# Gathered items in twos between single mixer products, VectorE's additions spread over its chains, keys and mixed rows in one bank and one transfer

## The edit

Softmax tiles: the product for queries, keys and mixed rows is split into one for queries (three banks in turn) and one for keys and mixed rows (512 columns in one bank, two in turn). ScalarE scales keys and mixed rows in one step into one buffer, and one transfer stores them; the key stage loads them with one transfer a group. VectorE takes the queries' part alone, and one addition follows each step of its chain. TensorE takes items in twos: before the queries' product, before the other, and after it. Key groups take 10 items in place of 9.

Pair loop: 22 items a pair. `up` takes two items after each second block, `down` two after each fourth, so that each has 8 among its products; six follow around `turn_z` and `turn_q`, and `turn_q` of the next pair but one stands at the end of the lap. On VectorE `back` moves to the start of the next lap, `front` gets its mean and variance from `bn_aggr`, and has 8 additions between its steps (`paced`, `sparse`). The output bias is added to M (divided by the number of heads), not to each pair.

```diff
@@ -191,8 +191,7 @@
     xT_d = dram("xT_d", (NT * P, C))
     gt_d = dram("gt_d", (NT * P, C))
     q_d = dram("q_d", (NT * P, C))
-    k_d = dram("k_d", (NT * P, C))
-    xm_d = dram("xm_d", (NT * P, C))
+    kx_d = dram("kx_d", (NT * P, QK))
     chunk_d = dram("chunk_d", (WIDTH, P), I32)
     owner_d = dram("owner_d", (WIDTH, 1), I32)
     etile_d = dram("etile_d", (P, 1), I32)
@@ -267,8 +266,9 @@
             groups = sb("groups", [P, 30 * C])
             slots = lambda at, n, width: cut(groups, at * C, n * width).rearrange("p (s c) -> p s c", s=n)
             xn, xT, xTq, W12 = slots(0, 4, C), slots(4, 4, C), slots(8, 4, C), slots(12, KC, C)
-            lg, q, xm = slots(14, 2, QK), slots(18, 2, C), slots(20, 2, C)
-            xg, xg2 = (cut(groups, n * 14 * C, 14 * C).rearrange("p (b t c) -> p b t c", b=2, t=7) for n in range(2))
+            lg, q, kx = slots(14, 2, C), slots(16, 2, C), slots(18, 2, QK)
+            kxg = cut(groups, 0, 28 * C).rearrange("p (b t a c) -> p b t a c", b=2, t=7, a=2)
+            xg, xg2 = kxg[:, :, :, 0, :], kxg[:, :, :, 1, :]
             qx, xr, xp, h = (cut(groups, n * 4 * C, 4 * C).rearrange("p (s t c) -> p s t c", s=2, t=2) for n in range(4))
             z2, qT, z2T = (cut(groups, (16 + 2 * n) * C, 2 * C).rearrange("p (k c) -> p k c", k=2) for n in range(3))
             hT = cut(groups, 22 * C, HB * C).rearrange("p (j c) -> p j c", j=HB)
...
@@ -403,6 +405,8 @@
 
 
             turn_bank = lambda n: bank[4 + n % 2 * 3]
+            q_bank = lambda n: bank[3 + n % 3][:, 0:C]
+            kx_bank = lambda n: bank[6 + n % 2][:]
             item_bank = lambda i: bank[i // 2 % 3][:, i % 2 * C:i % 2 * C + C]
             up_bank = lambda n, j: bank[5 + (n * HB + j) % 3]
 
@@ -421,9 +425,9 @@
             assert sum(after_cols.values()) + sum(after_rows.values()) == NT
 
 
-            PER_SOFT = (3, 3)
-            PER_K = 9
-            PER_PAIR = (4, 4, 4, 9)
+            PER_SOFT = 6
+            PER_K = 10
+            PER_UP, PER_FRONT, PER_TURN = 8, 8, 6
 
             def sign_of(k, b):
                 if k <= 13:
...
@@ -515,9 +520,7 @@
                 for n in range(NT):
                     s = n % 2
                     sp.wait_ge(kx_ready, n + 1)
-                    sp.dma_start(rows_of(k_d, n), lg[:, s, C:QK]).then_inc(kx_out[s], 16)
-                    sp.wait_ge(xm_ready, n + 1)
-                    sp.dma_start(rows_of(xm_d, n), xm[:, s]).then_inc(xm_out[s], 16)
+                    sp.dma_start(rows_of(kx_d, n), kx[:, s]).then_inc(kx_out[s], 16)
                     if n + 4 < NT:
                         load_x(n + 4)
                     if n:
@@ -525,15 +528,14 @@
                 store_q(NT - 1)
                 for s, n in ((0, PAIRS + 1), (1, PAIRS)):
                     sp.wait_ge(kx_out[s], 16 * n)
-                    sp.wait_ge(xm_out[s], 16 * n)
                     sp.wait_ge(q_out[s], 16 * n)
 
                 for g in range(NG):
                     if g >= 2:
                         sp.wait_ge(kv_mm, g - 1)
                         sp.wait_ge(k_sum, g - 1)
-                    for to, d in ((xg, k_d), (xg2, xm_d)):
-                        sp.dma_start(to[:, g % 2], d.rearrange("(g t p) c -> g p t c", p=P, t=7)[g]).then_inc(kx_in[g % 2], 16)
+                    sp.dma_start(kxg[:, g % 2].rearrange("p t a c -> p t (a c)"),
+                                 kx_d.rearrange("(g t p) c -> g p t c", p=P, t=7)[g]).then_inc(kx_in[g % 2], 16)
 
 
                 def load_pair(n):
@@ -717,36 +719,39 @@
                 spread = lambda a: a.unsqueeze(2).broadcast_to([P, HEADS, HD])
                 link(v.memset(kmax[:], -3.0e38))
 
+                def spaced(ins):
+                    ch.tick(ins)
+                    gather(1)
+                    ch.settle()
+
                 def soft(n):
                     s, used = n % 2, LAST if n == NT - 1 else P
                     qn, qp = by_head(q[:, s]), by_head(q[:, 1 - s])
-                    v.wait_ge(qkx_mm, n + 1)
-                    at_least(v, kx_out[s], 16 * (n // 2))
-                    link(v.scalar_tensor_tensor(lg[:, s], bank[4 + s][:], rz[:, n:n + 1], RBb[:], ALU.mult, ALU.add))
-                    v.sem_inc(kx_ready, 1)
-                    ch.tick(v.tensor_reduce(mx[:], by_head(lg[:, s, 0:C]), AX, ALU.max))
+                    v.wait_ge(q_mm, n + 1)
+                    at_least(v, q_shift, n - 1)
+                    ch.tick(v.scalar_tensor_tensor(lg[:, s], q_bank(n), rz[:, n:n + 1], RBb[:, 0:C], ALU.mult, ALU.add))
+                    gather(1)
+                    ch.settle()
+                    v.sem_inc(q_taken, 1)
+                    ch.tick(v.tensor_reduce(mx[:], by_head(lg[:, s]), AX, ALU.max))
+                    gather(1)
+                    ch.settle()
+                    at_least(v, q_out[s], 16 * (n // 2))
+                    v.tensor_tensor(qn, by_head(lg[:, s]), spread(mx[:]), ALU.subtract).then_inc(q_shift, 1)
+                    gather(1)
                     if n:
                         v.wait_ge(q_exp, n)
-                        ch.tick(v.tensor_reduce(sx[:], qp, AX, ALU.add))
-                        ch.settle(1)
-                    else:
-                        ch.settle()
-                    at_least(v, q_out[s], 16 * (n // 2))
-                    v.tensor_tensor(qn, by_head(lg[:, s, 0:C]), spread(mx[:]), ALU.subtract).then_inc(q_shift, 1)
-                    if n:
-                        ch.settle()
-                        ch.tick(v.reciprocal(sx[:], sx[:]))
-                    gather(PER_SOFT[0])
-                    if n:
-                        ch.settle()
+                        spaced(v.tensor_reduce(sx[:], qp, AX, ALU.add))
+                        spaced(v.reciprocal(sx[:], sx[:]))
                         v.tensor_tensor(qp, qp, spread(sx[:]), ALU.mult).then_inc(q_ready, 1)
-                        v.wait_ge(q_ready, n)
-                    v.wait_ge(q_shift, n + 1)
-                    link(v.tensor_tensor(kmax[0:used, :], kmax[0:used, :], lg[0:used, s, C:QK], ALU.max))
-                    gather(PER_SOFT[1])
+                    gather(1 if n else 3)
+                    v.wait_ge(kx_ready, n + 1)
+                    at_least(v, k_seen, n)
+                    v.tensor_tensor(kmax[0:used, :], kmax[0:used, :], kx[0:used, s, 0:C], ALU.max).then_inc(k_seen, 1)
 
                 for n in range(NT):
                     soft(n)
+                v.wait_ge(k_seen, NT)
                 v.sem_inc(kmax_done, 1)
                 v.wait_ge(q_exp, NT)
                 final_q = by_head(q[:, (NT - 1) % 2])
@@ -767,7 +772,7 @@
                 gather(4)
 
                 def shift_k(g):
-                    v.wait_ge(kx_in[g % 2], 32 * (g // 2 + 1))
+                    v.wait_ge(kx_in[g % 2], 16 * (g // 2 + 1))
                     v.tensor_tensor(xg[:, g % 2], xg[:, g % 2], kmax_b[:].unsqueeze(1).broadcast_to([P, 7, C]),
                                     ALU.subtract).then_inc(k_sub, 1)
 
@@ -799,38 +804,57 @@
                 v.sem_inc(kv_ready, 1)
                 v.wait_ge(M_mm, 1)
                 for m in range(KC):
-                    link(v.tensor_scalar(M[:, m, :], bank[4][:, m * C:m * C + C], rden[:, m:m + 1], None, ALU.mult))
+                    link(v.scalar_tensor_tensor(M[:, m, :], bank[4][:, m * C:m * C + C], rden[:, m:m + 1], bob[:], ALU.mult, ALU.add))
                 v.sem_inc(M_ready, 1)
 
 
                 flat = lambda a: a.rearrange("p t c -> p (t c)")
 
-                def front(n, between):
+                def front(n, items):
                     s, nt = n % 2, nt_of(n)
                     hs = h[:, s, 0:nt]
+                    until = done + items
+
+                    def paced(ins):
+                        ch.tick(ins)
+                        gather(min(1, until - done))
+                        ch.settle()
+
                     v.wait_ge(h_mm, n + 1)
                     v.wait_ge(pair_in[s], 48 * (n // 2 + 1))
-                    link(v.tensor_tensor(flat(hs), bank[4][:, 0:nt * C], flat(xr[:, s, 0:nt]), ALU.add))
-                    v.sem_inc(h_taken, 1)
-                    link(v.tensor_tensor(hs, hs, bob[:].unsqueeze(1).broadcast_to([P, nt, C]), ALU.add))
+                    v.tensor_tensor(flat(hs), bank[4][:, 0:nt * C], flat(xr[:, s, 0:nt]), ALU.add).then_inc(h_taken, 1)
+                    v.wait_ge(h_taken, n + 1)
                     for t in range(2):
-                        link(v.bn_stats(pst[:, t, :], h[:, s, t % nt, :]))
-                    mean_var(v, link, pst, pm[:], pv[:], pa[:])
-                    gather(between)
-                    link(v.tensor_scalar(pa[:], pv[:], LN_EPS, None, ALU.add))
-                    rsqrt(v, link, pr[:], pa[:], pb[:])
+                        paced(v.bn_stats(pst[:, t, :], h[:, s, t % nt, :]))
+                    for t in range(2):
+                        ch.tick(v.bn_aggr(pmv[:, t, :], pst[:, t, :]))
+                    ch.settle()
```

(132 more changed lines are left out.)

## The computation

```python
xn = _layernorm(x, axis=-1)
x = x + gnn(xn, src, dst) + mix(xn[None])[0]
x = x + ffn(_layernorm(x, axis=-1)[None])[0]

def gnn(x, edge_row, edge_col):                  # called with (src, dst)
    agg = jax.ops.segment_sum(x[edge_col], edge_row, num_segments=N_NODES)
    return ((agg + x) @ W1 + b1) @ W2 + b2

def mix(fx):                                     # 8 heads of 32
    h = linear_no_attn(layernorm(fx, ln1_w, ln1_b)) + fx
    y = layernorm(h, ln2_w, ln2_b)
    return gelu(y @ W1.T + b1) @ W2.T + b2 + h   # 256 to 1024 to 256

def linear_no_attn(x):
    x_mid = x @ Wx.T + bx                        # then split into heads
    q = softmax(x_mid @ Wq.T, axis=-1)           # over the 32 features of a head
    k = softmax(x_mid @ Wk.T, axis=-2)           # over all nodes
    v = x_mid @ Wv.T
    return (q @ (k.T @ v)) joined over heads @ Wo.T + bo

def ffn(x):                                      # 8 experts, the best 2 of each token
    ...
```

## Where the time went without the edit

| | |
|---|---|
| time, median of 3 runs | 2498.79 us (2497.26 to 2502.26) |
| the profiled execution's own time | 2502.48 us |
| its span | 2500.6 us |
| PE busy | 2016.6 us (81%) |
| DVE busy | 1805.3 us (72%) |
| POOL busy | 1306.1 us (52%) |
| ACT busy | 761.6 us (30%) |
| gathers (L479 POOL) | x880, 898.6 us, mean 1021 ns |
| item products (L1126 PE) | x1760, 470.7 us |
| item additions (L710 DVE) | x880, 368.5 us, mean 419 ns |

### One profiled run, no edit

The page is one execution under the profiler, slowest core; times in us unless marked ns, Lnnn a source line. Parts: engine busy times, 40 slices in busy tenths (PEclk is TensorE's granted clock), DMA queues, the critical chain, the costliest instruction groups (busy, mean ns, idle before and its releaser), DMA issues. The chain is left out here.

```text
span 2500.6 us, 37522 instructions
## 1 busy us (share of the span) xinstructions
PE 2016.6 (81%) x11060; PEld 1729.6 (69%) x11060; DVE 1805.3 (72%) x3550; ACT 761.6 (30%) x1591; POOL 1306.1 (52%) x1134
## 2 busy tenths in 40 slices
PE   4556377777756688888888898885599999999997
PEld 2445244444445577777777777785599999999997
DVE  9677566666666566666666666664789999999996
ACT  1334000001001111111111111115066666666664
POOL 0000377677767366666666666620055556655563
PEclk9787698988978799988999998975999999999999
DMA  5233155555557233333333333342278888888884
GB/s 183 86 108 108 57 161 163 154 153 157 153 179 222 85 109 112 109 113 107 111 111 102 107 107 114 101 131 82 101 220 235 235 228 225 236 235 230 225 233 93
DMA packets 261058, 374.06 MB, mean 150 GB/s; under 512 B 37865, under 2 KB 214126, under 8 KB 260943
## 3 DMA queue, kind: packets, MB, share of 16 engines
q1 hardware_dynamic: 192084, 222.96, 28.0%
q0 software_dynamic: 64096, 145.69, 22.6%
q10 hardware_dynamic: 4762, 4.06, 0.5%
HBM read 305.54 MB, written 67.05 MB: 149 GB/s over the span
## 5 line engine op out<-in xcount | busy, mean ns | idle before, releaser
L479 POOL DMA_INDIRECT b_arena<-gt_d,b_idx x880 | 898.6, 1021 | 456.4 <-issue 238.8
L710 DVE TENSOR_TENSOR g_acc<-g_acc,b_bank 128x256 f32 x880 | 368.5, 419 | 409.0 <-PE b_bank L1126 296.8
L1126 PE MATMUL b_bank<-b_arena,b_hot 128*128 128x256 f32 x1760 | 470.7, 411 | 144.3 <-DVE g_acc L710 129.2
L1126 PEld LDWEIGHTS b_bank<-b_arena,b_hot 128*128 128x128 f32 x1760 | 347.9, 203 | 231.7 <-issue 95.0
L1654 PE MATMUL b_bank<-b_part 128*128 128x256 f32 x2688 | 334.4, 284 | 3.7 <-DVE b_part L1750 3.7
L1620 POOL DMA_INDIRECT out<-b_yw,r_slot_row x112 | 205.6, 1835 | 249.4 <-DVE b_yw L1746 232.3
L1654 PEld LDWEIGHTS b_bank<-b_part 128*128 128x128 f32 x2688 | 329.1, 193 | 4.0 <-issue 4.0
L1707 ACT ACTIVATE b_hT<-b_bank,w_vec 128x256 f32<-128x256 f32 x448 | 225.2, 503 | 205.6 <-PE b_bank L1654 204.0
L1668 PE MATMUL b_bank<-b_w_hi,b_part 128*128 128x256 f32 x896 | 257.9, 288 | 0.0
L1668 PE MATMUL b_bank<-b_w_lo,b_part 128*128 128x256 f32 x896 | 253.3, 283 | 0.0
L1668 PE MATMUL b_bank<-b_w_hi,b_h_lo 128*128 128x256 f32 x896 | 253.2, 283 | 0.0
(11 more groups left out here) (299 smaller groups left out, 2947.8 us busy)
## 6 DMA issues: line engine op xcount, KB each, us to landing
w_E<-in_ffn_W SPq DMA_DIRECT2D x112, 1024.0 KB, 6.6
b_arena<-gt_d,b_idx POOLq DMA_INDIRECT x880, 2.8
w_b2e<-in_ffn_b SPq DMA_DIRECT2D x56, 128.0 KB, 3.4
g_acc<-in_x SPq DMA_DIRECT2D x7, 896.0 KB, 16.5
xn_d<-b_groups SPq DMA_DIRECT2D x49, 128.0 KB, 1.8
xT_d<-b_groups SPq DMA_DIRECT2D x49, 128.0 KB, 1.8
gt_d<-g_acc SPq DMA_DIRECT2D x49, 128.0 KB, 1.8
b_groups<-xT_d SPq DMA_DIRECT2D x49, 128.0 KB, 3.4
```

Of the source, the lines that this page charges most:

```text
L479: pool.indirect_dma_start(out=rows[:, i % RING], out_offset=None, in_=gt_d, in_offset=bass.IndirectOffsetOnAxis(ap=idx_s[:, i:i + 1], axis ...
L710: v.tensor_tensor(tile, tile, item_bank(i), ALU.add).then_inc(added, 1)
L1126: pe.matmul(item_bank(i), hot[:, i // UNIT % 2, i % UNIT], rows[:, i % RING], start=True, stop=True).then_inc(summed, 1)
```

## A guess before measuring

The prediction took GpSimd's gather plus issue as the floor in softmax tiles and pairs. Softmax 14, pairs 67 and items running out early 12, less 8 for keys, gave 85 us off 2499: 2415 us predicted, range 2380 to 2465.

## On the chip

Faster: a run takes 5.3% less time than it did.

The kernel takes 2370.09 us (median of 4 runs, 2367.53 to 2375.23); the kernel before takes 2500.53 us beside it. The ratio is 0.9473, 95% interval 0.9438 to 0.9509: 130 us less. The forecast was 2415 us with a range of 2380 to 2465, so the time lies 10 us under the range. The profiled execution took 2367.53 us, its span is 2365.7 us.

A forecast was written before the change was run, and what follows sets the result against it.

The forecast's parts named there:

- GpSimd's gather as the floor: Softmax tiles and pair loop: gathers never overlap; GpSimd alone needs 1.30 us an item in the tiles, 1.31 in the pairs.
- What stopped the gathers: Pair loop: bursts starve on VectorE, then VectorE waits for products; GpSimd's stops on TensorE, 205.5 us, can be won back.
- the 21: Pair loop: 21 items a pair at 1.56 us each, so a pair takes 32.7 us before the change.
- The lap: Pair loop: 28.9 us floor for 22 items plus one microsecond of stops, 29.9 us; 2.8 us over 24 pairs, 67 us.
- Items that run out before the last pair: End of the pair loop: items run out before the last pair ends, some 12 us saved.
- TensorE's floor of 28.8 us: Pair loop: TensorE busy 347.4 of 400 us, 28.4 us a pair, and about 0.4 us more with one more item.
- Softmax tiles: 49 softmax tiles: at most 28 us lies above GpSimd's floor of 7.8 us a tile; half taken, 14 us saved.
- Keys: Key stage: six more items cost about 8 us.
- The way to a slower kernel: VectorE's normalisation chain waits for TensorE's products, transposes start late; 1.5 us a pair above 32.7 gives about 2535 us; slower 0.08.

## Afterwards

### Why the prediction missed, and what was right in it

The main cause of the 130 us is in the pair loop, 111.2 us of the profiled span's 134.9. There the change gives a pair 22 items, which is whole banks of two, in place of 21, and it lets the items' additions run in time, by a shorter chain on VectorE or by a new order of items and additions. Then TensorE no longer stops for additions, GpSimd no longer stops for TensorE, and the gathers follow one another without a stop. With 22 items alone, everything else as before, the kernel took 2444.45 us against 2501.8, and its pair stage 48 us less. With the shorter chain of VectorE's layer norm added to that, it took 2397.94 us, the pair stage another 53 us less, 101 of 111. (These stages are read from one traced execution each, with 22 items alone the longest of six; by the median times the two steps are 57 and some 45 us.) Of the first 48 us, 31 lie in the first 23 of the 24 laps (a lap is the time from one pair to the next), where banks are whole; 17 lie behind them and come mostly from items that run out sooner. Before, long and short laps took turns, and TensorE stopped for additions for 4.3 us or more in each long one and for 2.2 to 2.9 us in each short one (900 to 1400 us). With 22 items it stopped for 2.1 to 2.9 us in each lap, 40.5 us in these 500 us, and with the shorter chain for 13.6 us in them.

- **GpSimd's gather as the floor: right.** The prediction set a gather (0.95 us, 1.015 us on average in the pairs) plus 0.30 us of issue as the bound that the change could reach. A small fill on GpSimd behind each gather, which lengthened the step from one gather to the next from 1.25 to 1.33 us, added 71 us to the kernel after and 5 us to the kernel before, in one run each. The gather's 0.95 us is not the transfer: the landing takes 2.8 us (median) in both pages. The Trainium skill, "Perfetto Trace Analysis", section "DMA Instruction — SWDGE (GPSIMD)", says that the recorded end of such an instruction is the last descriptor written, not the data moved; the trace agrees, 0.95 against 2.8 us.
- **What stopped the gathers: the waits right, their cause missed.** The prediction had bursts of items starve on VectorE and VectorE wait for products, and took two placements as the remedy: TensorE's items in twos between the products, and additions between the steps of VectorE's chain. Both waits are in the trace of the kernel before (in one lap 4.38 us of TensorE's and 2.06 us of VectorE's). With TensorE's bursts put back the kernel took 2378.95 us, with the additions put behind the chain 2373.76 us, with both placements undone 2371.89 us, against 2370.09. Neither placement is needed beside the other parts. The step that failed is the 21: it was used only as a count, though two items share a bank and VectorE waits for both. Laps of 33.6 and 30.7 us took turns in the kernel before, and at 22 items they became 30.9 us each. Whether the placements would have made up for cut banks, with 21 items kept, was not tried.
- **Two remedies for one stop.** The chain lost about two microseconds: a bias addition of 0.69 us, and seven small steps of 1.40 us for which two aggregates of 0.24 us stand. They mattered while the order stood as before (a lap of 30.94 us with the long chain, 28.83 us with the short one), and little with the new order (29.03 and 28.62 us). So the shorter chain and the new order stand in for each other. Which part of the new order does it, the placements or the moves of `back` and `turn_q`, was not tried with the long chain.
- **The lap: the term that was mis-sized.** 29.9 us were forecast (a floor of 28.9 us and one microsecond of stops); 28.62 us were measured. Over 24 laps that is 31 us, most of the 45 us by which the forecast of 85 us fell short. There were hardly any stops, and the floor itself fell to 1.30 x 22 = 28.6 us, since the mean gather took 1.00 us in the loop where 1.015 us had been read. So the lap lies on the floor, and the microsecond allowed for stops was not needed.
- **Items that run out before the last pair: right.** 12 us were forecast; the last lap and the stretch behind it took 15 us less, of which some 4 are what every lap lost.
- **TensorE's floor of 28.8 us: wrong.** It took busy time read at a granted clock of 0.88 to 0.95 as fixed. With the stops gone the clock was 1.00 and TensorE busy 464.5 of 500 us, 26.6 us a lap with an item more. The mean product of `up` went from 394 to 377 ns. (The price of an item's product was low as well: 0.4 us in the prediction, 470.7/880 = 0.53 us of TensorE's busy time.) That leaves two microseconds a lap; that an order of bursts or a longer chain hides in them is inferred.
- **Softmax tiles: a little low.** 14 us were forecast as half of what lay above GpSimd's floor, and 18.4 us were measured; an item takes 1.33 us there, which is what GpSimd needs alone (a mean gather of 1.03 us and 0.30 us of issue). Which part of the new order does it was not tried by itself.
- **Keys: a little off.** Six items more were put at 8 us; the stage grew by 1.9 us.
- **Not foreseen:** the first gather starts 5.4 us earlier. In the runs with the new softmax order it started at 292.0 to 296.5 us, in those with the old one at 297.3 to 298.3 us. The queries' products of the first two tiles have moved behind the unpacking of the edges; that this is the reason was not tried.
- **The way to a slower kernel** was a chain that waits for TensorE's products between its steps, so that the transposes behind it start late. The first half came about and the second did not. In the lap of the kernel after that ends at 1228.90 us the first addition in the chain waits 2.66 us for its product; the chain's last step before the transposes (L842) still ends at 1226.25 us, before `down` is through, and the transposes (L1236) follow TensorE's items without a wait:

```profile
1220.80 0.42 DVE L712 TENSOR_TENSOR g_acc<-g_acc,b_bank 128x256 f32 x1 [2.66 <-PE b_bank L1160]
...
1225.49 0.76 DVE L842 TENSOR_SCALAR b_groups<-b_groups,b_pmv,b_pair 128x256 f32<-128x256 f32 x2
...
1228.26 0.60 PE L1236 MATMUL b_bank<-g_ident,b_groups 128*128 128x128 f32 x4
```

That VectorE waits for both products of a bank before it reads is not to be loosened lightly: the Trainium skill, "PSUM — Partial Sum Buffer", section "PSUM bank collisions raise a hardware error", says that TensorE writing a bank while VectorE reads it is an error and not a wait. No run here shows such a collision; what the trace of the kernel before shows is the price of the order that avoids it where a bank is cut: an addition in VectorE's chain stood still for 2.06 us in one lap.

### What to carry to other kernels

Where two results share a bank and the reader waits for both, make every burst a whole number of banks; laps that took turns in length were the sign of a cut one here. Before spreading work finely, ask which single wait ends last in the gap: here one item more a pair and two microseconds off a chain did 101 of 111 us, and the new order stood in for the shorter chain, at 22 items. To learn whether an engine sets the pace, lengthen its step a little and see whether the whole follows.

### What the runs showed of the hardware that was not expected

- A GpSimd fill of 128x128 took 0.22 us as recorded but lengthened the interval between two gathers by only 0.08 us, as the idle time of 0.30 us ahead of a gather shrank to 0.16 us.
- The same 880 fills cost the kernel before 5 us, no more than the spread of its runs without them (2496.34 to 2505.41 us), and the kernel after 71 us (one run each).
- TensorE was granted its full clock through the pair loop once its stops of up to 4.5 us for additions were gone: 1.00 in each 100 us stretch from 900 to 1500 us, against 0.88 to 0.95 before. With 22 items alone, where stops of up to 2.7 us stayed, it was 0.93 to 0.97 from 900 to 1400 us.
